# A decoder layer in a five-deep software pipeline: order of the work inside one turn

### What does this kernel compute?

```python
x = layernorm(x + softmax(causal(q @ k.T * 8**-0.5)) @ v @ o_proj)       # self-attention, 16 heads
# retention: query = x, key and value = ctx, rotated by position
sim = (xpos(x @ W_Q) @ xpos(ctx @ W_K).T) * decay_mask
ret = (ret - mean_per_head) / sqrt(var_per_head + 1e-5)                   # ret = sim @ v
x = layernorm(x + (ret * silu(query @ g_w.T + g_b)) @ out_w.T + out_b)
# mixture of experts
gates = sigmoid(x @ expert_sel.T);  keep the 4 largest per token, else 0
x = layernorm(x + sum_e (relu(x @ keys[e]) * gate[e]) @ values[e])
```

### What was edited?

The down-projection of an expert block comes two blocks after its hidden block instead of one, with four buffers `hidden` instead of two; the last two of a tile fall into the next turn. The weighted sums of a pair come after the second block of the next pair instead of at the pair's own end, with a second set of `simT` buffers. In the joint part the attention's output projection stands before the first expert block. The retention's output projection moves from pair 1 to pair 0, the gate's projection from pair 3 to pair 1, and the gate's sigmoid and the third norm move with their inputs. The sigmoid of the choice of experts is done as Exp, Ln, Exp on ScalarE instead of Exp there and an addition and a reciprocal on VectorE.

```diff
-        simT = [sb(f"simT{n}", [P, 2, 4 * S]) for n in range(2)]
+        simT = [[sb(f"simT{m}{n}", [P, 2, 4 * S]) for n in range(2)] for m in range(2)]
-        hidden = [sb(f"hidden{n}", [P, TOK]) for n in range(2)]
+        hidden = [sb(f"hidden{n}", [P, TOK]) for n in range(4)]
-        FILL = [("joint", "first", 1), ("joint", "values", 1), ("joint", "turned", 1), ("joint", "late", 1),
+        FILL = [("joint", "first", 1), ("joint", "turned", 1), ("joint", "late", 2),
...
 # TensorE: expert blocks
                         if g is not None:
                             hidden_of(g, k)
-                        if k >= 1:
-                            if g is not None:
-                                from_experts(g, k - 1)
-                        elif e is not None:
-                            from_experts(e, BLOCKS - 1)
+                        if k < 2:
+                            if e is not None:
+                                from_experts(e, BLOCKS - 2 + k)
+                        elif g is not None:
+                            from_experts(g, k - 2)
...
 # TensorE, joint part
-                fill("joint", "first")
                 if t is not None:
                     if f is not None:
                         pe.wait_ge(ret_set, 4 * f + 4)
                     pe.wait_ge(attnT_set, t + 1)
                     for c in range(PAIRS):
                         last = mm(M[:, c * P:(c + 1) * P], attnT[:, c * P:(c + 1) * P], woT,
                                   start=True, stop=True)
                     last.then_inc(pe_o, 1)
...
+                fill("joint", "first")
...
 # TensorE, pairs
+                    if r is not None:
+                        scores(p)
                     fill(f"pair{p}", "one")
...
                     fill(f"pair{p}", "two")
+                    if r is not None and p > 0:
...
+                        weighted(p - 1)
                     if a is not None:
                         for n in range(2):
...
+                    if f is not None and p == 0:
+                        if e is not None:
+                            pe.wait_ge(h_set[2], e + 1)
+                        pe.wait_ge(gated_set, f + 1)
...
+                        last.then_inc(pe_out, 1)
+                    if t is not None and p == 1:
+                        copied(1)
+                        mm(M[:, :], wgT, x1T[:, :], start=True, stop=True).then_inc(pe_gate, 1)
...
                     fill(f"pair{p}", "three")
+                if r is not None:
+                    if f is not None:
+                        pe.wait_ge(gatesT_set, f + 1)
+                    weighted(PAIRS - 1)
...
 # ScalarE
+                    if e is not None and p == 1:
+                        act.wait_ge(stored, 16 * e + 16)
+                        norm_apply(2, e, out_tok, out_set)
+                    if f is not None and p == 1:
+                        if g is not None:
+                            act.wait_ge(x2c_set, g + 1)
+                        norm_apply(1, f, x2_tok, x2_set)
                     if f is not None and p == 2:
                         act.wait_ge(pe_sel, f + 1)
                         run(sel_e[:, :, :], M[:, 0:PAIRS * E], ACT.Exp, scale=-1.0).then_inc(sel_exp, 1)
+                        act.wait_ge(sel_exp, f + 1)
+                        run(sel_d[:, :, :], sel_e[:, :, :], ACT.Ln, bias=one).then_inc(sel_log, 1)
+                        act.wait_ge(sel_log, f + 1)
+                        run(sel_g[:, :, 0:E], sel_d[:, :, :], ACT.Exp, scale=-1.0).then_inc(sel_inv, 1)
+                    if t is not None and p == 2:
+                        run(sw[:, :], sw[:, :], ACT.Ln, bias=one).then_inc(sw_log, 1)
+                        act.wait_ge(sw_log, t + 1)
+                        run(sw[:, :], sw[:, :], ACT.Exp, scale=-1.0).then_inc(sw_inv, 1)
...
 # VectorE, third pair
-                        dve.wait_ge(sel_exp, f + 1)
-                        v.tensor_scalar(sel_d[:, :, :], sel_e[:, :, :], 1.0, None, ALU.add).then_inc(sel_add, 1)
-                        dve.wait_ge(sel_add, f + 1)
-                        v.reciprocal(sel_g[:, :, 0:E], sel_d[:, :, :]).then_inc(sel_inv, 1)
```

More of the change, by code:

```diff
@@ L320, in from_experts @@
                 pe.wait_ge(hid_set, 16 * g + k + 1)
-                mm(Y[:, :], vals_sb[:, k, :], hidden[k % 2][:, :],
+                mm(Y[:, :], vals_sb[:, k, :], hidden[k % 4][:, :],
                    start=(k == 0), stop=(k == BLOCKS - 1)).then_inc(pe_y, 1)
@@ new lines, in scores @@
+                def scores(p):
+                    if a is not None:
+                        if p == 0:
+                            pe.wait_ge(qT_set, a + 1)
+                            pe.wait_ge(v_set, 4 * a + 4)
+                        else:
+                            pe.wait_ge(probsT_set, 8 * a + 2 * p)
+                    if t is not None:
+                        if p == 0:
+                            pe.wait_ge(k2_set, t + 1)
+                            pe.wait_ge(v2_set, 4 * t + 4)
+                        else:
+                            pe.wait_ge(decayed, 8 * t + 2 * p)
+                        wait_apart(pe, consts_in, 16, q2_exp_set, 4 * t + p + 1)
+                    if a is not None:
+                        wait_apart(pe, consts_in, 16, k_exp_set, 4 * a + p + 1)
+                        for c in range(2):
+                            for n in range(GROUPS):
+                                rows = slice(32 * n, 32 * n + 32)
+                                last = mm(B4[S * c:S * c + S, bank_of(n, c), 0:4 * S],
+                                          qT[rows, (2 * p + c) * S:(2 * p + c + 1) * S],
+                                          k_exp[rows, p, :, c * S:(c + 1) * S], start=True, stop=True)
+                    if t is not None:
+                        for c in range(2):
+                            for n in range(GROUPS):
+                                rows = slice(32 * n, 32 * n + 32)
+                                b = n % 2 ^ c
+                                last = mm(B4[S * c:S * c + S, bank_of(n, c), 4 * S:8 * S],
+                                          k2T[rows, (2 * p + b) * S:(2 * p + b + 1) * S],
+                                          q2_exp[rows, p, :, b * S:(b + 1) * S], start=True, stop=True)
+                    last.then_inc(pe_pair, 1)
@@ new lines, in copied, with weighted @@
+                def copied(p):
+                    if p > 0 and t is not None:
+                        pe.wait_ge(ret_set, 4 * t + p)
+                    if p > 0 and a is not None:
+                        pe.wait_ge(raw_set, 4 * a + p)
+                def weighted(p):
+                    copied(p)
+                    if t is not None:
+                        pe.wait_ge(decayed, 8 * t + 2 * p + 2)
+                        last = weighted_values(p, v2_pad, ret_weights, M[:, 0:P])
+                    if a is not None:
+                        pe.wait_ge(probsT_set, 8 * a + 2 * p + 2)
+                        last = weighted_values(p, v_pad, attn_weights, M[:, P:2 * P])
+                    last.then_inc(pe_rets, 1)
@@ L386, in turn @@
                     mm(B4[:, 1, :], wq2r[:, :], x1T[:, :], start=True, stop=True).then_inc(pe_q2, 1)
+                    token_values(cT, wv2c[:, :], B4[:, 3, :]).then_inc(pe_v2, 1)
                 fill("joint", "late")
                 for p in range(PAIRS):
[L391 to L419, removed]
@@ L420, in turn @@
-                    if r is not None:
[L421 to L441, removed]
-                    fill(f"pair{p}", "one")
[L443 to L456, removed]
+                    if r is not None:
+                        scores(p)
@@ L459, in turn @@
                             pe.wait_ge(gvar_set, f + 1)
+                        elif t is not None:
+                            pe.wait_ge(h_set[0], t + 1)
                         pe.wait_ge(yT_set, e + 2)
@@ L463, in turn @@
                         last.then_inc(pe_ytok, 1)
[L464 to L471, removed]
+                    if f is not None and p == 2:
+                        if t is not None:
+                            pe.wait_ge(sw_exp, t + 1)
+                            pe.wait_ge(gsum_set, t + 1)
+                        elif a is not None:
+                            copied(1)
+                        pe.wait_ge(x2_set, 4 * f + 4)
+                        turned(M, x2_tok).then_inc(pe_x2T, 1)
+                    fill(f"pair{p}", "two")
+                    if r is not None and p > 0:
+                        if p == 1:
+                            if f is not None:
+                                pe.wait_ge(h_set[1], f + 1)
+                            elif e is not None:
+                                pe.wait_ge(h_set[2], e + 1)
+                            elif t is not None:
+                                pe.wait_ge(h_set[0], t + 1)
+                        if p == 2:
+                            if f is not None:
```

(139 more changed lines are left out.)

89 lines of the change are left out of this document (26 added, 63 removed).

### What does the profiler show before the change?

One profiled execution on the slowest core, in us unless ns is written; L12 is line 12 of the kernel. 1 busy time (PEld: TensorE's weight loads), 2 busy tenths in 40 slices (PEclk: granted clock), 3 DMA queues, 4 the chain that ended last, 5 costly groups with the idle time before them and its releaser, 6 DMA issues.

```text
span 1130.0 us, 24209 instructions
## 1 busy us (share of the span) xinstructions
PE 903.5 (80%) x9104; PEld 555.3 (49%) x9104; DVE 741.5 (66%) x1706; ACT 459.6 (41%) x1059; POOL 402.2 (36%) x374
## 2 busy tenths in 40 slices
PE   4566657888888887888888887888888887889876
PEld 2334344555555554555555554555555554545443
DVE  1546475849677775949676785959677785946443
ACT  2334344344444444444434344454444354442211
POOL 3234434334344424334344334334344334322100
PEclk9967789999999999999999999999999999989899
DMA  5010007080613416080624417080623407070752
GB/s 164 1 29 2 28 24 157 2 180 1 144 45 90 98 43 145 9 179 0 138 50 92 96 33 155 9 179 0 139 49 84 104 25 154 9 151 13 150 120 60
DMA packets 59474, 89.01 MB, mean 79 GB/s; under 512 B 3376, under 2 KB 22064, under 8 KB 59184
## 3 DMA queue, kind: packets, MB, share of 16 engines
q1 hardware_dynamic: 59440, 88.54, 35.4%
HBM read 83.28 MB, written 5.24 MB: 78 GB/s over the span
## 4 chain that ended last, share of the span: by engine, by line
PE 39%; DVE 33%; issue 9%; ACT 7%; POOL 6%; DMA 3%; DVEq 1%; SPq 1%; POOLq 0%; ACTq 0%
PE expert_sum L321 10%; DVE probs L759 8%; DVE hidden L693 5%; PE third L291 5%; DVE simT L767 5%; PE four L479 3%; PE four L404 3%; ACT x_tok L546 2%; PE four L417 2%; DVE stats L676 2%; PE hid L313 2%; DVE row_max L763 2%; DVE shift L685 2%; PE third L471 2%; POOL q2T L865 2%
## 5 line engine op out<-in xcount | busy, mean ns | idle before, releaser
L321 PE MATMUL expert_sum<-hidden,vals_sb 128*128 128x512 f32 x512 | 274.0, 617 | 81.0 <-DVE hidden L693 81.0
L693 DVE SCALAR_TENSOR_TENSOR hidden<-hid,gate_bc 128x512 f32<-128x512 f32 x256 | 174.7, 684 | 134.8 <-PE hid L315 119.5
L876 POOL TENSOR_TENSOR probs<-probs,row_max 128x512 f32<-128x512 f32 x128 | 133.6, 1044 | 333.4 <-DVE row_max L763 333.4
L597 ACT ACTIVATE probs<-probs 128x512 f32<-128x512 f32 x128 | 80.7, 631 | 281.2 <-POOL probs L876 281.2
L313 PE MATMUL hid<-x2T_hi,keys_hi 128*128 128x512 f32 x256 | 151.5, 592 | 25.4 <-POOL x2T_lo L851 25.4
L759 DVE TENSOR_TENSOR probs<-four,const 128x512 f32<-128x512 f32 x128 | 87.7, 685 | 112.9 <-PE four L417 92.3
L321 PEld LDWEIGHTS expert_sum<-hidden,vals_sb 128*128 128x128 f32 x512 | 90.1, 189 | 133.8 <-DVE hidden L693 117.0
L479 PE MATMUL four<-const,probs 128*128 128x128 f32 x512 | 84.3, 313 | 35.5 <-DVE simT L767 19.8
L479 PEld LDWEIGHTS four<-const,probs 128*128 128x128 f32 x512 | 70.6, 163 | 74.5 <-ACT probs L597 28.9
L315 PE MATMUL hid<-x2T_hi,keys_lo 128*128 128x512 f32 x256 | 101.4, 396 | 0.0
L314 PE MATMUL hid<-x2T_lo,keys_hi 128*128 128x512 f32 x256 | 101.0, 395 | 0.0
(11 more groups left out here) (113 smaller groups left out, 1409.5 us busy)
## 6 DMA issues: line engine op xcount, KB each, us to landing
gate_bc<-gate_rows SPq DMA_DIRECT2D x32, 1024.0 KB, 16.1
gate_bc<-gate_rows SPq DMA_DIRECT2D x64, 256.0 KB, 4.6
gate_bc<-gate_rows SPq DMA_DIRECT2D x32, 512.0 KB, 8.5
xT<-in_x_T SPq DMA_DIRECT2D x16, 256.0 KB, 10.6
cT<-in_ctx_T SPq DMA_DIRECT2D x16, 256.0 KB, 8.1
x_tok<-in_x SPq DMA_DIRECT2D x16, 256.0 KB, 8.4
out<-out_tok SPq DMA_DIRECT2D x16, 256.0 KB, 2.3
gate_bc<-in_keys_T SPq DMA_DIRECT2D x1, 1024.0 KB, 10.1
```

What stands on the lines that cost most here:

```text
L321: mm(Y[:, :], vals_sb[:, k, :], hidden[k % 2][:, :], start=(k == 0), stop=(k == BLOCKS - 1)).then_inc(pe_y, 1)
L693: v.scalar_tensor_tensor(out=hidden[k % 2][:, :], in0=HB[k % 2][:, :], scalar=0.0, in1=gate_bc[:, k, :], op0=ALU.max, op1=ALU.mult).then_i ...
L876: gp.tensor_tensor(s, s, top, ALU.subtract).then_inc(shifted, 1)
```

### What were the times without the change?

| | before |
|---|---|
| time, median of 3 runs | 1132.32 us (1131.61 to 1133.88) |
| profiled execution | 1131.78 us, span 1130.0 us |
| TensorE (PE) busy | 903.5 us, 80% of the span |
| VectorE (DVE) busy | 741.5 us, 66% |
| ScalarE (ACT) busy | 459.6 us, 41% |
| GpSimd (POOL) busy | 402.2 us, 36% |
| chain that ended last | PE 39%, DVE 33%, issue 9%, ACT 7%, POOL 6%, DMA 3% |
| mean granted clock of TensorE | 0.956 |

### What was expected?

The prediction took TensorE's program order, waiting for short chains on other engines, as the bound. 3 us in the joint part and 3 in the pairs, times 14 turns, gave 84 us; likeliest time 1045 us, range 1015 to 1085.

### What happened to the run time?

Run time went down by 11.2%.

The changed kernel takes 1005.89 us (median of 4 runs, 1003.7 to 1008.43) against 1131.96 us: ratio 0.8885, 95% interval 0.886 to 0.8909, so 126 us or 11% less.

A forecast was written before the change was run, and what follows sets the result against it.

The forecast's parts named there:

- No engine is full, and the turn is bound by TensorE's program order: Whole loop turn: TensorE's long in-order queue waits for short chains on other engines, idle 9.2 of 62.6 us.
- about 3 us are won in the joint part: Joint part: output projection starts 3 to 4 us earlier; TensorE's own work then limits the gain to about 3 us.
- 3 of the remaining 5.2 us: Four pairs: TensorE idle time outside the joint part; 3 us won before VectorE's work and the softmax become the limit.
- 2.0 us of the chain: Third pair: sel_d and sel_g leave VectorE, taking 2.0 us off the chain, for shorter steps on ScalarE.
- A full turn takes 62.6 us: Loop: the length taken for one full turn, with TensorE computing for 53.4 us of it and idle for 9.2.
- Two turns' worth, 12 us: Four partly filled turns around the twelve loop turns: together they win as much as two turns, at 6 us each.
- The way to the other side: Pair 1: ScalarE's back-to-back norms and later gates delay TensorE; 2 us net loss per turn gives 1160 us; chance of slower 0.05.
- 14 x 6 = 84 us: Whole kernel: 6 us won in each of twelve loop turns plus two turns' worth around them, 84 us in all.

### Why was the prediction wrong: the direction held, the size did not?

The main cause of the 126 us is that TensorE no longer stands idle in its in-order queue: its waits fell from 9.6 to 2.1 us per loop turn, with the same products. Over eleven loop turns its idle time fell by 81 of the 94 us won there; the other 13 are busy time, about 12 of it in seven stretches of before in which products ran at half clock. The largest wait was that of each down-projection for VectorE's hidden block, 5.6 us per turn. With the down-projections one block behind again and the rest of the change kept (only ScalarE's copy of `expert_sum` was put earlier), that wait is back in full and the kernel takes 1082.1 us, 79 us more. But that distance does it only together with the rest: as the only change it won 27 us, and the rest without it 46 us (1128.6 to 1082.1). The remaining 50 us or so of the 126 are won only by both together.

The reason is the order of one queue. With the distance alone, the 5.6 us for the hidden blocks were gone, but TensorE came sooner to other waits, 2.8 us per turn for the copied expert gates ahead of the gate's projection above all, and the joint part kept its own 4.0 us: the waits fell only from 9.6 to 8.3 us per turn. With the rest alone they fell to 6.2, since the joint part was free and the 5.6 us stayed. Both together brought them to 2.1, 2.8 us less than the two falls would give. The Trainium skill, "TensorE: Matmul & The Clock Gate", section "Step-by-step: what each phase is for", says that products keep program order and only weight loads are pulled ahead. The traces agree: in the run with the distance alone the softmax transposes stood behind the waiting gate projection, and started as soon as it was done, though their exponentials had ended before it began.

Point by point:

- No engine is full, and the turn is bound by TensorE's program order: right, and the result bears it out. TensorE was busy 53 of 55.1 us of a turn afterwards.
- With the output projection ahead of block 0 about 3 us are won in the joint part, not more: right in kind, too small. The joint part fell from 20.4 to 16.3 us, by 4.2, because all its idle time went. Block 0 put back ahead of the projection, alone, cost 3.6 us per turn and 58 us in all.
- In the pairs 3 of the remaining 5.2 us are won, as VectorE and the softmax become the limit: the pairs gave 3.3 us in the turn shown, so the size held. VectorE was not the limit, though: it was busy 33.9 of the 38.8 us and still waited for TensorE's products. Of the softmax 1.2 us per turn of waiting for the exponentials are left.
- The addition and the reciprocal of the choice's sigmoid are 2.0 us of the chain, which leave VectorE: this failed as a price. The two put back on VectorE cost 0.3 us per turn. With ScalarE's version VectorE waits 2.3 us for it, and with its own it waits 1.3 us for the input; and the two take 1.18 us there, since the addition, 1.13 us before, takes 0.23. A row on the chain of before says nothing of the slack behind it once the chain has gone elsewhere, nor that the row keeps its length.
- A full turn takes 62.6 us: this failed. Eleven turns, from the fifth to the last copy of kT (one per turn), average 63.65 us; two of each three took 64.3. The 62.6 us are the length of a short turn, and the window that I read with it, 426.0 to 488.6 us, was a piece of a long one, which took 64.3 us from copy to copy; its granted clock of 0.97 was the sign of a stretch at half clock. After, the turns are nearly alike, 55.07 us on average. The missed 1.06 us makes 12 us over eleven turns.
- Two turns' worth, 12 us, in the partly filled turns around the twelve of the loop: this failed. Cut at the same eleven turns, the forecast of 6 us in each of 14 has 66 us inside and 18 outside; measured were 94 and 31. The fourth turn, the first with experts, went from 62.9 to 52.7 us alone.
- The way to the other side, that two norms back to back on ScalarE in pair 1 hold up pair 2: it did not come. TensorE waits 0.6 us per turn for the second norm.

So the sum 14 x 6 = 84 us fell 42 us short: a loop turn gave 8.6 us and not 6. 1.2 us per turn in the joint part, 0.3 in the pairs and 1.06 from the base, times eleven, are 28 us, and 13 us lie ahead of and behind those turns. (84 us off 1132 are 1048 us, not the 1045 that was forecast.) The first step that failed was to take one turn as the turn; it, the joint part and the turns around the loop were each 12 to 13 us short, and only the three together lead out of the range.

The long turns of before hold a stretch at half clock. Windows of the kernel before, a stretch with the wait for the hidden block in pair 3, and the one after it:

```profile
412.30:415.70 3.40, 1.49 (x6) 0.79 (x5) 3.37 (x7) 1.22 (x3) 2.09 (x2) 1.00 0.00 0
415.70:419.10 3.40, 3.40 (x8) 1.69 (x7) 2.94 (x7) 0.81 (x4) 0.00 (x0) 0.51 0.07 19
```

TensorE was busy for 1.49 of 3.40 us, and then worked for 3.4 us at half of full speed, the lower level of 1.2 GHz, which cost about 1.7 us. The same two stretches in a short turn:

```profile
540.50:543.90 3.40, 1.50 (x7) 0.73 (x6) 3.37 (x6) 0.87 (x2) 2.09 (x2) 1.00 0.00 0
543.90:547.30 3.40, 3.40 (x16) 2.26 (x17) 3.29 (x7) 2.08 (x5) 0.00 (x0) 1.00 0.07 19
```

Here the same wait was followed by full speed. So the wait comes in every turn and the half clock behind it in two of three; what decides between them is not shown. In the changed kernel the loop ran at a clock of 1.00 throughout, against 0.98.

How much of the 50 us won only jointly belongs to each pairing of the parts was not run. The parts taken away one at a time cost 79 us (the distance), 58 (the place of block 0), 34 (the deferred weighted sums), 25 (the early gate) and at most a few (the sigmoid); their sum is far above 126, so their effects are not independent.

### What carries over to other kernels?

Where one in-order engine has several waits per turn, removing one of them can move much of the time to the next; count the engine's idle time by what released it, over several turns, and judge a change by how much of the whole sum it takes away. A producer and its consumer on two engines need enough distance that the consumer never meets a result just being made, and everything else that can hold up the same queue has to be moved out of the way together with it. Before multiplying a turn by their number, compare the lengths of several turns, each from one instruction to the same one a turn later.

### What did the runs show of the hardware?

The granted clock fell to half in a steady loop, in two of three turns, after a stretch in which TensorE had been busy for 1.49 of 3.40 us. The Trainium skill, "TensorE: Matmul & The Clock Gate", section "What's actually happening", says that the lower rate is the default and activity lifts it. The rows here agree in part, 0.51 after the sparse stretch and 1.00 in the dense loop; but the third turn kept 1.00 after a stretch as sparse, 1.50 of 3.40 us.

The 128x128 addition on VectorE that finishes the choice's sigmoid took 1.13 us in 13 of the 16 tiles of the kernel before. There it began 0.23 us after a GpSimd operation of 1.27 us, `x1b_tok`, and ended 0.08 us after the end of that operation. Put back on VectorE in the changed kernel, where no GpSimd operation ran beside it, it took 0.23 us in every tile. So its length went with the GpSimd operation beside it.
